# Two layers of attention and routed experts on one Trainium2 core: new step tables, four token buffers, and the first run's copies at other steps

## The chip, the core and the metric

The kernel runs on one core of one Trainium2 chip. Five engines work side by side: TensorE (PE, with its weight loads as PEld), VectorE (DVE), ScalarE (ACT), GpSimd (POOL) and SyncE (SP, which here only issues transfers). They meet through semaphores alone. The metric is the device time of one launch in microseconds (us); lower is better.

## The reference

There are 8 sequences of 1024 tokens with 256 features. Two layers follow each other. Each normalises, and adds causal attention with 16 heads of 16 and a mixture of 8 experts of which two work on each token:

```
x  = L0_attn_x                                   # (8, 1024, 256)
xn = layernorm(x)
x  = x + attn0(xn) + moe0(xn)     # moe0: relu(xn W1 + b1) W2 + b2, 2 of 8 experts, weights = raw scores
xn = layernorm(x)
x  = x + attn1(xn) + moe1(xn)     # moe1: xn We + be, 2 of 8 experts, softmax gates made to sum to 1
```

In both layers attention is softmax(q k / 4) v under a causal mask, and its result is multiplied by Wo (layer 1 adds bo). All of it is float32.

## The kernel before

**Runs and steps.** A run is one sequence in one layer; there are 16. They alternate between two sequences: runs 0 and 1 are layer 0, runs 2 and 3 are layer 1, 4 and 5 layer 0 again, and so on. A run's attention is cut into 48 units: 8 sets (4 groups of heads, for the first and then the second half of the queries), of 4 key tiles for the first half and 8 for the second. One unit is one *step*. Every engine executes the same list of steps, each its own part, and stays together with the others by semaphores alone; so an engine may be ahead by as much as the buffers allow.

**What a step holds for TensorE.** Always: four products of the next sets' queries and keys, of which VectorE takes row maxima (`maxima`, line 1087, bank `pmx`); four score products of the step's own unit (`scores`, line 1074, bank `pst`), which ScalarE exponentiates into `probs`; and the products of the unit before with v (`attend`, line 1137, bank `po`). GpSimd masks the units on the diagonal (`causal`, line 590). Every other step turns one tile of 128 tokens of the experts (`turn_tokens`, line 1095), and one or two steps later come its products (`hidden`, line 1106, layer 0 alone; `expert_out`, line 1121). There are 23 tiles in a run.

**What the tables place.** Everything else belongs to a certain step of a run, counted from the run's first unit: negative steps lie in the run before, so -9 is step 39 of it, and 52 is step 4 of the run after. `STATS` and `NORMALISE` are the layernorm on VectorE, `XT` and `VALUES` the transposes of xn and the v products, `PROJ` the eight query and key projections (line 1207), each with a split into three bf16 parts on ScalarE, VectorE (`split_projection`, line 988) and GpSimd (`low_parts`, line 596). `GATES` and `GATE_PLACES` hold the 28 pieces of the routing on VectorE; a place is a quarter of a step, counted from `GATES`. `SCATTER` writes the tokens to their experts' slots, two transfers a step by GpSimd (line 570); `TILE0` is the step at which the first expert tile is turned. `GATHER` and `COMBINE` fetch the experts' rows back (line 582) and add them to x (line 968). `Y` is the output projection (line 1176), which VectorE adds to x (`add_attention`, line 957). `STORE` and `LOAD_X` move x. `PACK0`, `ATTENTION1`, `PACK1`, `ORDER` and `CLEAR1` are done once, in the first run: copies of expert weights and loads of the second layer's on ScalarE's queue, reordering on VectorE, and the clearing of the second slot table, 2944 KB, on SP's queue.

**What sets the order.** The tables, in the order in which each engine's `step` function is written. `pmx` has four banks and `pst` three, used in turn: TensorE writes the next one only when the one that used it four (three) places before has been read. SP's queue is one list in program order too: while it waits for a semaphore, everything behind it waits:

```
            def load_tokens(q, t):
                m = tile_no_of(q, t)
                if t == 0:
                    sp.wait_ge(scattered, (q + 1) * NPICK * 16)
                if m >= XRING:
                    sp.wait_ge(st_full, st_done("tokens", *divmod(m - XRING, NTILE)))
```

The first tile of a run can thus be loaded only when all 16 scatter transfers have landed. Its weights (`load_weights`, line 500) come one step ahead of its turn in the same queue.

Of the kernel before, what the change touches and what calls it, by code (L numbers as in the profile page):

```python
# [31 lines left out]
CH = T // BANK  # L32
# [14 lines left out]
NR = NB * LAYERS  # L47


def layer(q):  # L50
    return q % (2 * LAYERS) // 2
# [10 lines left out]
NU = len(UNITS)  # L62
# [18 lines left out]

NTILE = 2 * T // P + E - 1
SLOTS = NTILE * P
XRING, WRING, YRING, GRING = 2, 3, 2, 8
QRING, KRING = 5, 3
W_OUT, W_BIAS, W_ALL = KD * D, 2 * KD * D, 2 * KD * D + KD
NPICK = 2 * NT


STATS = {0: (-43, -42), 1: (-37, -36)}  # L90
DEVIATIONS = {0: -41, 1: -35}
NORMALISE = {0: (-40, -39), 1: (-34, -33)}
XT = {(0, 0): -38, (0, 1): -37, (1, 0): -32, (1, 1): -31}
VALUES = (-36, -35, -34, -33, -30, -29, -28, -27)
GATES = -26
GATE_PLACES = [0, 2, 3] + list(range(8, 21)) + list(range(24, 36))
GATE_ROWS = GATES + 5
SCATTER = tuple(-18 + a // 2 for a in range(NPICK))
PROJ = {(0, 0): -26, (0, 1): -24, (0, 2): -18, (0, 3): -16, (1, 0): -10, (1, 1): -8, (1, 2): -2, (1, 3): 0}
LOAD_Q = (-19, -15, -11, -7, 1, 5, 13, 19)  # L100
LOAD_K = (-17, -13, -9, -3, -1, 9, 16, 25)
TILE0 = -7
GATHER = tuple(42 + a // 2 for a in range(NPICK))
COMBINE = tuple(a + 3 for a in GATHER)
OT = (18, 50)
Y = (23, 31, 53, 54)
STORE = (49, 55)
LOAD_X = (-45, -40)
END = max(STORE) + 1

PACK0, ATTENTION1, ORDER, PACK1, CLEAR1 = 4, 1, (-35, 10), 28, 2
BEGIN = min(STATS[0])


# [23 lines left out]
def tile_turned(g, later=0):  # L138

    q, s = divmod(g - later - TILE0, NU)  # L140
    return (q, s // 2) if 0 <= q < NR and s % 2 == 0 and s // 2 < NTILE else None


def tile_hidden(g):
# [76 lines left out]
def attention_moe_kernel(nc, A, out):  # L221
    ctx = ExitStack()
    with ctx:
# [106 lines left out]
        mx_read = sem("mx_read")  # L330
# [22 lines left out]
        combined = sem("combined")  # L353
# [23 lines left out]
        def mx_done(*key):  # L377
            return MX[key] + 1
# [31 lines left out]
        def _(sp):  # L410
# [96 lines left out]
            def step(g):  # L507
                if tile_out(g, 1):
                    store_tile(*tile_out(g, 1))
                if tile_turned(g, -2):  # L510
                    load_tokens(*tile_turned(g, -2))
                if tile_turned(g, -1):
                    load_weights(*tile_turned(g, -1))
                for n, q in at_step(g - 1, TURN):
                    load_maxima(q, n)
                for (c, n), q in at_step(g - 2, PROJ):
                    if n % 2:
                        store_parts(q, c, n // 2)
                for n, q in at_step(g, LOAD_Q):
                    load_q(q, n)  # L520
                for n, q in at_step(g, LOAD_K):
                    load_k(q, n)
                for c, q in at_step(g, STORE):
                    if layer(q) == LAYERS - 1:
                        store_x(q, c)
                for c, q in at_step(g, LOAD_X):
                    if q >= 2 and layer(q) == 0:
                        sp.wait_ge(x_stored[q % 2][c], 16 * (batch(q) // 2))
                        load_x(q, c)
# [262 lines left out]
        def _(dve):  # L792
# [6 lines left out]
            def statistics(q, c, half_chunk):  # L799
                ts = range(c * HT + half_chunk * 2, c * HT + half_chunk * 2 + 2)  # L800
                if half_chunk == 0:
                    if layer(q) == 0:
                        dve.wait_ge(x_loaded[q % 2][c], 16 * (batch(q) // 2 + 1))
                    elif c == 0:
                        dve.wait_ge(combined, (q - 2) * NPICK + NPICK // CH)
                    else:
                        dve.wait_ge(mx_read, mx_done("y", q - 2, 2 * CH - 1))
                for t in ts:
                    ins = dve.bn_stats(stats[:, t], x[:, q % 2, t])
                link(ins)  # L810
                for t in ts:
                    ins = dve.bn_aggr(mv[:, t], stats[:, t])
                if half_chunk:
                    ins.then_inc(stat_ready, 1)
# [135 lines left out]
                                  ALU.mult).then_inc(mx_read, 1)  # L950

            def add_attention(q, b):
                if b == 2:
                    dve.wait_ge(combined, (q + 1) * NPICK)
                ps = full("y", q, b)
                rows = x[:, q % 2, 2 * b:2 * b + 2].rearrange("p t d -> p (t d)")
                dve.tensor_tensor(rows, ps[:], rows, ALU.add).then_inc(mx_read, 1)

            def combine(q, a):

                m = q * NPICK + a
                dve.wait_ge(gathered[m % GRING], 16 * (m // GRING + 1))
                if a == 0:
                    dve.wait_ge(mx_read, mx_done("y", q, 1))
                if a % 2:
                    dve.wait_ge(combined, m)
                row = x[:, q % 2, a // 2]
                dve.scalar_tensor_tensor(out=row, in0=yk[:, m % GRING], scalar=gpick[:, q % 2, a:a + 1],  # L968
                                         in1=row, op0=ALU.mult, op1=ALU.add).then_inc(combined, 1)
# [339 lines left out]
```

## Time and profile before

| | |
|---|---|
| median of 3 runs | 3130.11 us (3129.80 to 3135.68) |
| the profiled execution's own time | 3130.27 us |
| its span, first to last instruction | 3128.5 us |
| TensorE busy | 2990.4 us, 96% of the span |
| VectorE busy | 2354.3 us, 75% |
| ScalarE busy | 1975.0 us, 63% |
| GpSimd busy | 1023.8 us, 33% |

The profile is that of one execution. Busy times count an instruction from its start to its end, and a matrix product's end is modelled, so TensorE at 96% is not TensorE at its peak. "Idle before" is the time for which an engine stood still ahead of an instruction; the name behind the arrow is what ended it.

### The profile page before, as it was taken

The page shows a single profiled execution, that of the slowest core. Times are in us where ns is not written, and L with a number is a line of the kernel's source. Part 1 is how long each engine was busy: PE and PEld are TensorE (multiplying, and loading weights), DVE is VectorE, ACT ScalarE, POOL GpSimd, SP SyncE. Part 2 cuts the span into 40 slices and gives each one's busy share as a digit, 9 for nine tenths or more (in the row PEclk, how much of TensorE's full clock was granted, in tenths as well). Part 3 has the DMA queues.
Part 4 walks back from the last instruction along what each step waited for, and adds up shares of the span by engine and source line. Part 5 has one row for each costly group of instructions (what it writes and reads, how often), then busy time and mean ns, then how long its engine had stood idle before and what let it go on. Part 6 is the DMA issues. An engine that isn't in the chain of part 4 may idle for free.

```text
span 3128.5 us, 61821 instructions
## 1 busy us (share of the span) xinstructions
PE 2990.4 (96%) x19056; PEld 1578.8 (50%) x19056; DVE 2354.3 (75%) x7245; ACT 1975.0 (63%) x4954; POOL 1023.8 (33%) x1244
## 2 busy tenths in 40 slices
PE   5799999999999999999999999999999999999998
PEld 3455554445455554544445555454545555544443
DVE  5676778787787777878777787778878778787774
ACT  2466666666666666666676666666666666666665
POOL 4115134151432414334151331514334142241512
PEclk7899999999999999999999999999999999999999
DMA  6767455373654635446374563636547365453642
GB/s 187 205 165 214 146 159 158 105 211 109 191 180 143 194 120 183 136 141 186 105 228 132 172 183 121 198 97 175 158 135 218 118 201 151 150 169 96 196 129 78
DMA packets 328101, 496.01 MB, mean 159 GB/s; under 512 B 56832, under 2 KB 242656, under 8 KB 327776
## 3 DMA queue, kind: packets, MB, share of 16 engines
q1 hardware_dynamic: 293536, 416.99, 45.1%
q0 software_dynamic: 24576, 67.14, 6.9%
q10 hardware_dynamic: 9664, 7.93, 0.9%
q8 instruction: 157, 2.57, 0.3%
q14 instruction: 168, 1.38, 0.2%
HBM read 344.19 MB, written 152.84 MB: 159 GB/s over the span
## 4 chain that ended last, share of the span: by engine, by line
PE 80%; DVE 9%; issue 3%; ACT 3%; DMA 3%; POOL 1%; SPq 0%; DVEq 0%; ACTq 0%; POOLq 0%
PE po L1137 16%; PE pmx L1087 15%; PE pst L1074 13%; PE pst L1121 10%; PE pmx L1207 6%; PE pst L1106 5%; PE pst L1218 4%; PE pmx L1176 4%; PE pst L1095 3%; DVE pmx L836 3%; DMA xg<-x_slots 2%; PE pmx L1155 2%; PE pst L1143 2%; DVE x L968 1%; ACT probs L679 1%
## 5 line engine op out<-in xcount | busy, mean ns | idle before, releaser
L679 ACT ACTIVATE probs<-pst 128x512 f32<-128x512 f32 (+3 forms) x3072 | 1402.4, 496 | 412.7 <-PE pst L1074 408.3
L590 POOL TENSOR_SCALAR_AFFINE_SELECT probs<-probs 128x512 f32<-128x512 f32 x512 | 326.6, 638 | 1745.7 <-ACT probs L679 1744.6
L832 DVE TENSOR_REDUCE rmax<-pmx 128x1 f32<-128x512 f32 x1024 | 668.9, 683 | 145.8 <-PE pmx L1087 137.2
L1074 PE MATMUL pst<-qs,k_first 98*128 98x512 bf16 (+3 forms) x2048 | 690.1, 342 | 8.4 <-ACT probs L679 4.2
L1087 PE MATMUL pmx<-k_first,qs 96*128 96x512 bf16 (+2 forms) x2048 | 670.9, 345 | 20.6 <-DVE rmax L836 6.5
L836 DVE CUSTOM_DVE_ANT_0 pmx<-pmx,mask,rmax 128x128 f32<-128x128 f32 (+3 forms) x1024 | 534.5, 555 | 178.3 <-PE pmx L1087 169.6
L1137 PE MATMUL po<-probs,v 128*32 128x512 f32 (+3 forms) x6144 | 658.4, 501 | 4.0 <-POOL probs L590 4.0
L836 DVE CUSTOM_DVE_ANT_0 pmx<-pmx,mask 128x128 f32<-128x128 f32 (+3 forms) x1024 | 482.2, 510 | 163.3 <-PE pmx L1087 156.1
L1087 PEld LDWEIGHTS pmx<-k_first,qs 96*128 96x128 bf16 x2048 | 199.5, 98 | 363.0 <-issue 129.4
L1087 PE MATMUL pmx<-k_second,qs 96*128 96x128 bf16 (+3 forms) x1024 | 305.1, 302 | 27.9 <-DVE otok L948 14.1
L1074 PE MATMUL pst<-qs,k_second 98*128 98x512 bf16 (+3 forms) x1024 | 301.5, 301 | 2.4 <-ACT probs L679 1.9
L1074 PEld LDWEIGHTS pst<-qs,k_first 98*128 98x128 bf16 x2048 | 200.0, 98 | 177.2 <-ACT probs L679 49.9
L836 DVE DVE_READ_ACCUMULATOR2_ANT rmax<- 128x1 f32 x2048 | 287.5, 140 | 0.0
L570 POOL DMA_INDIRECT x_slots<-xn,slot x256 | 250.3, 978 | 76.4 <-issue 68.1
L582 POOL DMA_INDIRECT yk<-y_slots,slot x256 | 250.3, 978 | 61.6 <-issue 43.4
L701 ACT ACTIVATE ys<-pst 128x256 f32<-128x256 f32 x368 | 142.6, 388 | 184.6 <-PE pst L1121 133.5
L1207 PE MATMUL pmx<-xnT,wqk 128*128 128x512 f32 x512 | 247.6, 606 | 8.3 <-DVE rmax L836 5.5
L684 ACT ACTIVATE xgT<-pst 128x256 f32<-128x256 f32 x368 | 142.8, 388 | 151.4 <-PE pst L1095 148.6
L1137 PEld LDWEIGHTS po<-probs,v 128*32 128x32 f32 x6144 | 121.2, 108 | 219.6 <-issue 172.1
L596 POOL TENSOR_TENSOR parts<-rest,parts 128x512 bf16<-128x512 f32 x128 | 150.9, 1179 | 204.2 <-ACT parts L723 204.1
L1106 PE MATMUL pst<-xgT,wt 128*128 128x128 f32 x1472 | 197.0, 277 | 6.3 <-DMA wt<-in_b 6.1
L1121 PE MATMUL pst<-wt,hT 128*128 128x256 f32 x736 | 197.2, 390 | 3.2 <-ACT probs L679 3.2
(121 smaller groups left out, 3342.8 us busy)
## 6 DMA issues: line engine op xcount, KB each, us to landing
wt<-w_tiles SPq DMA_DIRECT2D x161, 513.0 KB
qk_parts<-parts SPq DMA_DIRECT2D x256, 192.0 KB
xg<-x_slots SPq DMA_DIRECT2D x368, 128.0 KB
y_slots<-ys SPq DMA_DIRECT2D x368, 128.0 KB
wt<-w_tiles SPq DMA_DIRECT2D x184, 256.0 KB
qs<-qk_parts SPq DMA_DIRECT2D x128, 192.0 KB
qs<-qk_parts SPq DMA_DIRECT2D x128, 128.0 KB
k_first<-qk_parts SPq DMA_DIRECT2D x64, 192.0 KB, 3.0
```

Of the source, the lines that this page charges most:

```text
L570: pool.indirect_dma_start(out=xg_dram[q % 2], out_offset=bass.IndirectOffsetOnAxis(ap=slot[:, q % 2, a:a + 1], axis=0), in_=xn[:, a // 2], ...
L582: pool.indirect_dma_start(out=yk[:, m % GRING], out_offset=None, in_=y_dram[q % 2], in_offset=bass.IndirectOffsetOnAxis(ap=slot[:, q % 2, ...
L590: pool.affine_select(out=tri, in_=tri, compare_op=ALU.is_ge, fill=0.0, base=0, pattern=[[0, GH], [1, P]], channel_multiplier=-1).then_inc( ...
L679: act.activation(probs[:, u % 2, j, 0:w], ps[:, 0:w], ACT.Exp, scale=DH ** -0.5).then_inc(st_read, 1)
L832: dve.tensor_reduce(rmax0[:, col:col + 1], src, AX_X, ALU.max).then_inc(mx_read, 1)
L836: dve.tensor_tensor_reduce(out=src, in0=src, in1=mask[:, BANK - (b - a):BANK], op0=ALU.add, op1=ALU.max, scale=1.0, scalar=rmax0[:, col:co ...
L1074: pe.matmul(ps[:, 0:w], keys[0:SROWS, j, k % HT * P:(k % HT + 1) * P], qs[0:SROWS, set_no(q, n) % QRING, j, a:a + w], start=True, stop=Tru ...
L1087: pe.matmul(bk[:, 0:b - a], qs[0:STACK, set_no(q, n) % QRING, j, t % HT * P:(t % HT + 1) * P], keys[0:STACK, j, 0:b - a], start=True, stop ...
L1106: mm = pe.matmul(ps[:, j * P:(j + 1) * P], wt[:, m % WRING, a:a + P], xgT[:, m % 2, k], start=(k == 0), stop=(k == KD - 1))
L1121: mm = pe.matmul(ps[:, 0:D], src[:, m % 2, k], wt[:, m % WRING, a:a + D], start=(k == 0), stop=(k == KD - 1))
L1137: mm = pe.matmul(po[HS * j:HS * (j + 1), BANK - w:BANK], v[:, q % 2, k, col:col + HS], probs[:, u % 2, j, 0:w], start=(k == 0), stop=(u in ...
L1207: mm = pe.matmul(ps[:], wqk[l][:, m, k, tile * P:(tile + 1) * P], xnT[:, k, c * BANK:(c + 1) * BANK], start=(k == 0), stop=(k == KD - 1))
```

## The change

The tables are laid anew. The projections of the first two pairs come earlier and the last pair later (`PROJ`), the output projection moves from steps 23, 31, 53, 54 to 45, 47, 51, 52 (`Y`), and the routing starts one step earlier with other gaps between its pieces. Scatter moves by one step, the expert tiles and the gather by two. Four token buffers replace two; a tile is loaded four steps ahead of its turn, except that the first two of a run are loaded together two steps ahead of the first. The one-time copies of the first run move to later steps. The waits that keep x right follow the new order of `Y` and `COMBINE`.

```diff
-XRING, WRING, YRING, GRING = 2, 3, 2, 8
+XRING, WRING, YRING, GRING = 4, 3, 2, 8
...
-STATS = {0: (-43, -42), 1: (-37, -36)}
+STATS = {0: (-44, -42), 1: (-38, -37)}
...
-GATES = -26
-GATE_PLACES = [0, 2, 3] + list(range(8, 21)) + list(range(24, 36))
+GATES = -27
+GATE_PLACES = [0, 2, 3, 8, 9, 10, 11, 12, 14, 15, 16, 18, 19, 20, 21, 22] + list(range(24, 36))
-SCATTER = tuple(-18 + a // 2 for a in range(NPICK))
-PROJ = {(0, 0): -26, (0, 1): -24, (0, 2): -18, (0, 3): -16, (1, 0): -10, (1, 1): -8, (1, 2): -2, (1, 3): 0}
+SCATTER = tuple(-19 + a // 2 for a in range(NPICK))
+PROJ = {(0, 0): -32, (0, 1): -26, (0, 2): -24, (0, 3): -17, (1, 0): -13, (1, 1): -10, (1, 2): 5, (1, 3): 7}
...
-TILE0 = -7
-GATHER = tuple(42 + a // 2 for a in range(NPICK))
+TILE0 = -9
+GATHER = tuple(40 + a // 2 for a in range(NPICK))
...
-Y = (23, 31, 53, 54)
-STORE = (49, 55)
-LOAD_X = (-45, -40)
+Y = (45, 47, 51, 52)
+STORE = (48, 53)
+LOAD_X = (-46, -41)
...
-PACK0, ATTENTION1, ORDER, PACK1, CLEAR1 = 4, 1, (-35, 10), 28, 2
+PACK0, ATTENTION1, ORDER, PACK1, CLEAR1 = 8, 6, (-35, 12), 32, 14
...
+def tokens_due(g):
+
+    q, s = divmod(g + 2 - TILE0, NU)
+    ahead = [(q, 0), (q, 1)] if s == 0 and 0 <= q < NR else []
+    later = tile_turned(g, -4)
+    return ahead + ([later] if later and later[1] > 1 else [])
...
-                if tile_turned(g, -2):
-                    load_tokens(*tile_turned(g, -2))
+                for q, t in tokens_due(g):
+                    load_tokens(q, t)
...
-                        dve.wait_ge(combined, (q - 2) * NPICK + NPICK // CH)
+                        dve.wait_ge(mx_read, mx_done("y", q - 2, 1))
...
-                if b == 2:
-                    dve.wait_ge(combined, (q + 1) * NPICK)
+                dve.wait_ge(combined, q * NPICK + (b + 1) * NPICK // (2 * CH))
...
-                if a == 0:
-                    dve.wait_ge(mx_read, mx_done("y", q, 1))
```

The first place where the order of instructions matters is VectorE in steps 24 and 25 of a layer-1 run that is followed by another. `pmx` rows are maxima, `gs`, `cgt`, `cge` and `graw` belong to the routing, `rest` is a projection's split, and `osum` and `otok` end a set of attention. Before:

```order
L866 TENSOR_TENSOR cgt<-gs 128x512
L836 ISA pmx,rmax<-pmx,mask,rmax 128x128
L836 ISA rmax 128x1
L868 TENSOR_TENSOR cge<-gs 128x512
...
L870 TENSOR_TENSOR cge<-cge,earlier 128x512
...
L873 TENSOR_TENSOR cgt<-cgt,cge 128x512
L836 ISA pmx,rmax<-pmx,mask,rmax 128x512
L836 ISA rmax 128x1
L875 TENSOR_REDUCE graw<-cgt 128x64
L945 TENSOR_SCALAR osum<-pmx 128x16
```

And now, eight lines lower in the file:

```order
L874 TENSOR_TENSOR cgt<-gs 128x512
L844 ISA pmx,rmax<-pmx,mask,rmax 128x128
L844 ISA rmax 128x1
L876 TENSOR_TENSOR cge<-gs 128x512
...
L878 TENSOR_TENSOR cge<-cge,earlier 128x512
L993 TENSOR_TENSOR rest<-pmx,parts 128x512
L844 ISA pmx,rmax<-pmx,mask,rmax 128x512
L844 ISA rmax 128x1
L881 TENSOR_TENSOR cgt<-cgt,cge 128x512
...
L883 TENSOR_REDUCE graw<-cgt 128x64
```

Before, the four large pieces from `cge` to `graw` all stood in step 25, between one maximum each. Now the first three are in step 24, which has the projection `rest`, and only `graw` is left in step 25.

The second place is SP's queue around a run's first expert tile, where `xg` is a tile of tokens, `wt` its weights, `y_slots` a result, `qs` and `k_first` queries and keys, and `mT` the maxima. Names in brackets are the semaphores that a row waits for. Before, from step 39:

```order
L505 DMA y_slots<-ys 128x256 [waits st_read]
L478 DMA xg<-x_slots 128x256 [waits st_full,scattered]
L442 DMA k_first<-qk_parts 48x2048 [waits qk_stored1,st_read]
L442 DMA k_first<-qk_parts 32x2048
L442 DMA k_first<-qk_parts 16x2048
L492 TENSOR_LOAD expert [waits st_full,w_packed1,experts_ready]
L492 ISA x2
L500 ISA
L500 DMA wt<-w_tiles 128x512
```

And now, from step 37:

```order
L513 DMA y_slots<-ys 128x256 [waits st_read]
L486 DMA xg<-x_slots 128x256 [waits st_full,scattered]
L486 DMA xg<-x_slots 128x256 [waits st_full]
L478 DMA qs<-mT 1x16x128 [waits mx_read]
L478 DMA qs<-mT 1x16x128
L450 DMA qs<-qk_parts 48x2048 [waits qk_stored1,st_read]
L450 DMA qs<-qk_parts 32x2048
L450 DMA qs<-qk_parts 16x2048
L500 TENSOR_LOAD expert [waits st_full,w_packed1,experts_ready]
L500 ISA x2
L508 ISA
L508 DMA wt<-w_tiles 128x512
```

Behind the wait for the scatter there now stand a second tile, two rows of maxima and three of queries ahead of the weights, where three rows of keys stood before.

The third place is GpSimd at the end of a run's scatter. `probs` is a mask of the diagonal, `parts` the last part of a split and `x_slots` the scatter. Before, steps 36 and 37:

```order
L590 AFFINE_SELECT probs<-probs 128x4x128 [waits st_read]
L570 DMA x_slots<-xn,slot 2944x256 x2
```

And now the last of them, in step 36:

```order
L598 AFFINE_SELECT probs<-probs 128x4x128 [waits st_read]
L604 TENSOR_TENSOR parts<-rest,parts 128x512 [waits mid_ready]
L578 DMA x_slots<-xn,slot 2944x256 x2
```

The last two transfers are issued one step earlier, with the last part of a split ahead of them that was not there.

## Rows read from the trace of the kernel before

**Rows 1.** The page's part 1: busy us, share of the span, instructions.

```profile
PE 2990.4 (96%) x19056; PEld 1578.8 (50%) x19056; DVE 2354.3 (75%) x7245; ACT 1975.0 (63%) x4954; POOL 1023.8 (33%) x1244
```

**Rows 2.** Waits of TensorE from 300 to 3090 us: total us, times, longest.

```profile
PE pmx L1087 <- DVE rmax L836: 18.0, 35, 1.3
PE pmx L1087 <- DVE otok L948: 15.8, 22, 0.9
PE pst L1095 <- DMA xg<-x_slots: 7.8, 9, 1.7
PE pmx L1207 <- DVE rmax L836: 5.3, 16, 0.4
```

**Rows 3.** Timeline of TensorE in run 6, step 26: start, us, instruction, [idle before].

```profile
1361.14 0.34 PE L1087 MATMUL pmx<-k_second,qs 96*128 96x384 bf16 x1 [1.28 <-DVE rmax L836]
```

**Rows 4.** Groups of VectorE by line: busy us, mean ns of one.

```profile
L873 DVE TENSOR_TENSOR cgt<-cgt,cge 128x512 f32<-128x512 f32 x16 | 15.7, 984 | 0.0
...
L875 DVE TENSOR_REDUCE graw<-cgt 128x64 f32<-128x512 f32 x16 | 10.9, 681 | 0.0
```

**Rows 5.** Timeline of TensorE in run 6, step 0.

```profile
1259.66 1.95 PE L1207 MATMUL pmx<-xnT,wqk 128*128 128x512 f32 x4 [0.40 <-DVE rmax L836]
```

**Rows 6.** Timeline of TensorE in run 6: first rows of steps 37 to 40, and one product.

```profile
1402.53 0.44 PE L1095 MATMUL pst<-ident,xg 128*128 128x128 f32 x2
...
1405.11 0.23 PE L1087 MATMUL pmx<-k_first,qs 96*128 96x128 bf16 x1
...
1407.73 1.03 PE L1121 MATMUL pst<-wt,xgT 128*128 128x256 f32 x4
...
1409.58 0.23 PE L1087 MATMUL pmx<-k_first,qs 96*128 96x128 bf16 x1
...
1411.04 0.23 PE L1087 MATMUL pmx<-k_first,qs 96*128 96x128 bf16 x1
```

**Rows 7.** Timeline of GpSimd in run 6, steps 36 to 40.

```profile
1402.37 0.64 POOL L590 TENSOR_SCALAR_AFFINE_SELECT probs<-probs 128x512 f32<-128x512 f32 x1 [1.68 <-ACT probs L679]
...
1407.52 0.96 POOL L570 DMA_INDIRECT x_slots<-xn,slot  x1 [0.30 <-issue]
...
1411.93 1.15 POOL L596 TENSOR_TENSOR parts<-rest,parts 128x512 bf16<-128x512 f32 x1
```

**Rows 8.** Timeline of SP's queue in run 6, steps 39 to 41: issue, us until the next.

```profile
1409.94 0.34 SPq L478 DMA_DIRECT2D xg<-x_slots  x1
1410.38 1.30 SPq L442 DMA_DIRECT2D k_first<-qk_parts  x3
1412.53 0.36 SPq L500 DMA_DIRECT2D wt<-w_tiles  x1
...
1416.03 1.18 SPq L470 DMA_DIRECT2D qs<-mT  x2
1417.31 1.45 SPq L442 DMA_DIRECT2D qs<-qk_parts  x3
```

**Rows 9.** Chain that ended last, before step 0 of run 0: start, us, what.

```profile
64.52 2.09 DMA xg<-x_slots
```

**Rows 10.** The page's part 6 and the list of transfers: KB each, median us to landing.

```profile
x<-in_x SPq DMA_DIRECT2D x16, 512.0 KB, 5.3
...
x_slots<-yk SPq DMA_DIRECT2D x2, 2944.0 KB, 15.7
```

**Rows 11.** Timeline of TensorE in run 0, steps 5 and 37.

```profile
122.06 0.69 PE L1095 MATMUL pst<-ident,xg 128*128 128x128 f32 x2 [9.61 <-DMA xg<-x_slots]
...
261.85 0.69 PE L1095 MATMUL pst<-ident,xg 128*128 128x128 f32 x2 [2.65 <-DMA xg<-x_slots]
```

**Rows 12.** Stretches in run 0 and all of run 6: us, busy by engine, PEclk the granted clock, DMA share.

```profile
104.60:129.30 24.70, 12.37 (x56) 6.75 (x52) 7.14 (x17) 6.00 (x14) 1.90 (x3) 0.65 0.83 248
261.50:268.30 6.80, 6.45 (x22) 2.94 (x22) 2.23 (x8) 2.60 (x6) 1.71 (x3) 0.50 0.75 218
1257.60:1437.30 179.70, 174.24 (x1104) 86.97 (x1107) 145.75 (x457) 117.08 (x288) 63.27 (x77) 1.00 0.50 145
```

More of the change, by code:

```diff
@@ L87 @@
 NPICK = 2 * NT
-STATS = {0: (-43, -42), 1: (-37, -36)}
[L91 to L94, printed above, removed]
-GATES = -26
-GATE_PLACES = [0, 2, 3] + list(range(8, 21)) + list(range(24, 36))
+STATS = {0: (-44, -42), 1: (-38, -37)}
+DEVIATIONS = {0: -41, 1: -36}
+NORMALISE = {0: (-40, -39), 1: (-35, -34)}
+XT = {(0, 0): -38, (0, 1): -37, (1, 0): -33, (1, 1): -32}
+VALUES = (-36, -35, -34, -33, -31, -30, -29, -28)
+GATES = -27
+GATE_PLACES = [0, 2, 3, 8, 9, 10, 11, 12, 14, 15, 16, 18, 19, 20, 21, 22] + list(range(24, 36))
 GATE_ROWS = GATES + 5
-SCATTER = tuple(-18 + a // 2 for a in range(NPICK))
-PROJ = {(0, 0): -26, (0, 1): -24, (0, 2): -18, (0, 3): -16, (1, 0): -10, (1, 1): -8, (1, 2): -2, (1, 3): 0}
+SCATTER = tuple(-19 + a // 2 for a in range(NPICK))
+PROJ = {(0, 0): -32, (0, 1): -26, (0, 2): -24, (0, 3): -17, (1, 0): -13, (1, 1): -10, (1, 2): 5, (1, 3): 7}
 LOAD_Q = (-19, -15, -11, -7, 1, 5, 13, 19)
 LOAD_K = (-17, -13, -9, -3, -1, 9, 16, 25)
-TILE0 = -7
-GATHER = tuple(42 + a // 2 for a in range(NPICK))
+TILE0 = -9
+GATHER = tuple(40 + a // 2 for a in range(NPICK))
 COMBINE = tuple(a + 3 for a in GATHER)
 OT = (18, 50)
-Y = (23, 31, 53, 54)
-STORE = (49, 55)
-LOAD_X = (-45, -40)
+Y = (45, 47, 51, 52)
+STORE = (48, 53)
+LOAD_X = (-46, -41)
 END = max(STORE) + 1
-PACK0, ATTENTION1, ORDER, PACK1, CLEAR1 = 4, 1, (-35, 10), 28, 2
+PACK0, ATTENTION1, ORDER, PACK1, CLEAR1 = 8, 6, (-35, 12), 32, 14
 BEGIN = min(STATS[0])
```

## The prediction

> **What bounds the kernel now.** I first read the busy shares [rows 1]: TensorE works 2990.4 of 3128.5 us, and no other engine comes above 75%. So the time is TensorE's list of work plus what it waits for. The change takes no product away: both versions have 19056 matrix instructions, and it only deals them out anew over the 48 steps of a run. The question is therefore which of TensorE's waits go and which come.
>
> The second view is the list of what TensorE waited for between 300 and 3090 us, the steady part [rows 2]. Three rows end on VectorE: 18.0 us in 35 waits, 15.8 us in 22 and 5.3 us in 16, 39.1 us in 73. One ends on the transfer of an expert tile's tokens: 7.8 us in 9. The idle time is counted from a product's modelled end. In [rows 3] the product ahead started at about 1359.48 and would have let the next start 0.22 later; that one started at 1361.14, 1.44 late, and 1.28 is shown. I add 0.16 for each wait: VectorE's come to 51 us, the tokens' to 9.
>
> The third view is the timeline, to see where they lie. In step 26 TensorE waits 1.28 us [rows 3] and then up to 0.9 for `otok` [rows 2], because VectorE is still in step 25, where four large pieces of the routing stand, two of about 0.98 us and two of about 0.68; one of each kind is shown [rows 4]. In steps 0 to 5 the cause is smaller and repeated: there VectorE combines the experts' rows, adds the output projection and splits the last projection, and TensorE waits 0.40 here and a little there [rows 5].
>
> **What the change removes.** *VectorE's heap.* The four pieces and the two after them are spread from step 23 to 26, three of them into a step with a projection, in which TensorE has up to 1.95 us more to do [rows 5]. By the durations of [rows 4] step 25 loses 0.98 + 0.98 + 0.68, 2.6 us in all, and keeps 0.68. TensorE can run ahead by four banks, about one step; the rest of the heap, some 0.7 us in a layer-1 run, may still show. In steps 0 to 5 the output projection and the last two projections of a run change places, so that each addition stands beside 1.9 us of products, and the combines come two steps earlier. I expect three quarters of the 51 us to go, 38; and shorter waits, which the list leaves out, to go with them, about a quarter of the same sum. I take 51, with 20 (only the heap's half) and 65 as bounds.
>
> *Token waits.* With four buffers a tile is asked for four steps ahead instead of two. Transfers of 128 KB take 2.09 us when nothing is in their way [rows 9] and two steps are some 7 us, so the 9 us of the steady part go for every tile but a run's first. I take 9; bounds 5 and 9.
>
> *The first run.* Steps 4 and 5 of run 0 take 24.70 us [rows 12], with one wait of 9.61 us for tokens [rows 11] that were queued behind the clearing of 2944 KB, which takes 15.7 us to land [rows 10]. TensorE was busy for 12.37 of them at a granted clock of 0.65, which is 8.0 at full clock; 17 us are lost. At step 14 the clearing meets steps of 4 to 5 us, four of them to its landing, and tokens that were asked for four steps ahead; only the weights of one tile, asked for behind it, can be late. I leave 1.5 us of the 17 (bounds 0 and 8). At step 37 of run 0 a wait of 2.65 us for tokens [rows 11] is followed by 6.80 us at a granted clock of 0.50 [rows 12], the lower of its two levels, 1.2 GHz; TensorE was busy for 6.45 of them, and at full clock that work takes about half, so 3.0 are lost, 5.6 with the wait. Both go with the deeper buffers. Against this, tiles now begin two steps earlier, and until step 0 of run 0 one more tile must pass through SP's queue one after the other; the output of the routing is ready about 1.5 us sooner, since fewer splits stand ahead of it. I take 2 us of loss (bounds -2 and 7). Together 15.5 + 5.6 - 2 = 19 us are gained. At the end the gather is over two steps sooner, but the last set's products end the chain: 1 us.
>
> **What the change adds.** The first tile of a run is the place against it. SP may load it only when all 16 scatters have landed. I count from the start of step 37, at 1402.53 [rows 6]. GpSimd's mask of step 36 starts 0.16 before that, as it waits for the exponentials [rows 7]. Today two masks and four scatters follow; the last scatter is issued at 1407.52, and SP's token load follows at 1409.94, 2.42 later [rows 7, 8]. Afterwards the last two scatters belong to step 36 and follow its mask directly, but with a split of 1.15 us in between: 0.64 + 1.15 + 0.16 + 0.96 + 0.30 - 0.16 = 3.1 us to the last issue, 5.5 to the token load, 7.6 until it lands.
>
> TensorE wants it at step 39, no longer 41. Step 37 was 2.58 us and loses a turn of about 0.3; step 38 was 4.47 and loses an expert product of 0.87 (1.03 with its end) [rows 6]. So step 39 begins at 2.3 + 3.6 = 5.9 us, and TensorE waits 1.7. In a layer-0 run these steps are about 1.1 us longer and it waits 0.6.
>
> The weights are worse. Behind the token load SP's queue now holds a second tile (0.44), two rows of maxima (1.28 with the gap), three of queries (1.45 and 0.1) and the read of the expert's number (0.85 from the end of the keys' rows to the weights' issue), by [rows 8]: with the first 0.44 itself the weights are issued 4.5 us after the first tokens, where it was 2.6. Their landing has no row. The nearest are 128 KB in 2.09 us [rows 9] and 512 KB in 5.3 [rows 10]; between them I take 3 us for layer 1's 256 KB and 4 for layer 0's 513 KB. After the tokens land, step 39 takes 1.46 + 0.3 [rows 6]. Layer 0 needs the weights 0.4 us into step 40, 4.3 us after the token load was issued, and has them after 8.5: 4.2 us. Layer 1 needs them behind the fourth maximum, 5.4 after, and has them after 7.5: 2.1.
>
> So the turn from one run to the next costs 1.7 + 2.1 = 3.8 us (layer 1 to 1, four times), 1.7 + 4.2 = 5.9 (1 to 0, three times), 0.6 + 4.4 = 5.0 (0 to 0, four times; a result's store stands ahead too) and 0.6 + 2.3 = 2.9 (0 to 1, four times): 64 us over 15 turns. Some small waits in steps 39 to 41 vanish in them; I take 60, bounds 25 and 80. Nothing covers this, since TensorE executes its list in order. GpSimd's masks, VectorE and ScalarE are caught up by then, and the stores and keys queued behind on SP have two steps or more.
>
> The new waits of VectorE cost nothing: an addition of the output projection now waits for combines that stand at least one step ahead of it in VectorE's own list, so they have run when it comes; behind it only maxima are queued, and if a gathered row came late, TensorE would wait as it does for `otok` today, at most 0.9 us [rows 2]. `STORE` and `LOAD_X` keep their distance to each other and to the statistics.
>
> A wait of this length can also bring the clock down. Run 6, with its wait of 1.28 us, had a clock of 1.00 throughout; the wait of 2.65 us in run 0 was followed by the 6.80 us at half [rows 3, 11, 12]. The Trainium skill, "TensorE: Matmul & The Clock Gate", section "HAM oscillation — how this bites in real kernels", says that a transfer wait which returns in every pass of a loop lets the clock fall anew in every pass. Worked out from the row alone, a fall costs 3.0 us; I count 5 us in all, some two falls, and leave the rest to a rival.
>
> **The sum.** Against the profiled execution's 3130.27 us (the median of the runs is 3130.11, the same): -51 - 9 - 19 - 1 + 60 + 5 = -15, so 3115 us. One large gain and one large loss nearly cancel, and the first run decides.
>
> **The rivals.** *First: the first tile comes in time.* Then 60 and 5 drop out: 3050 us. For it speaks that today this load is never waited for; against it that the chain above is made of rows with nothing spare, and that it would need the scatters 3 to 5 us earlier. *Second, on the other side: the clock falls at every first tile.* Fifteen falls of 3.0 us are 45 instead of 5: 3155 us, slower. For it speaks the row of run 0, against it run 6, whose shorter waits left the clock at 1.00 [rows 12]. It decides where the falls cost over 1.8 us a turn, 27 in all, instead of 5. By the page's rule it is this one that would come. *Third: VectorE's heap only moves.* Step 23 is now short for TensorE, since its output projection is gone, while up to four pieces of routing were put into it. If VectorE starts step 24 late, it stays late to step 26, and of the 51 us only 20 go: 3146 us. Against it: step 24 has a projection to catch up beside. *Fourth: the change does nothing,* as TensorE is busy 96%: 3130 us; the rows with waits speak against it, and I count it with the likeliest case's upper end.
>
> **How the numbers follow.** Chances: 0.54 for the likeliest, with a range of its own of 3098 to 3132 us; 0.16 for the first rival, 0.20 for the second, 0.10 for the third. The range for 8 in 10 goes from 3048 to 3152: it takes in about half of the first rival, half of the second and the third. A measurement of this kernel can tell about 0.2%, 6 us, from no change. Faster by more: three quarters of the likeliest and the whole first rival, 0.60. Within 0.2%: 0.17. Slower: 0.23.
>
> **What would show it.** In the profile after: no wait of TensorE over 1 us in step 26 and no tail of waits in steps 0 to 3; no wait of 9.61 us in run 0; but 15 times, just behind the last scatter, a wait of TensorE for `xg` of 0.5 to 2 us and within 3 us of it one for `wt` of 2 to 4.5 us. If the waits for `wt` are absent, the scatter or SP's queue was faster than I worked out, and the time is near 3050. If the granted clock is below 0.95 over a whole run, it is the second rival; if step 26 still waits, the third.

## The result, and the profile after

The changed kernel takes 3204.14 us (median of 8 runs, 3193.21 to 3206.14) against 3129.57 us for the kernel before (8 runs, 3123.56 to 3135.68): 1.0235 times as long, 95% interval 1.022 to 1.025. The prediction was 3115 us: the direction was wrong, and the range missed it. The profiled execution took 3199.24 us with a span of 3197.4.

The page's first part of the changed kernel: busy us, share of the span, instructions, to be held against [rows 1].

```profile
PE 3010.7 (94%) x19056; PEld 1592.3 (50%) x19056; DVE 2367.0 (74%) x7245; ACT 1971.2 (62%) x4954; POOL 1021.6 (32%) x1244
```

The same 19056 products keep TensorE busy 20.3 us longer than before, and it stands idle for 3197.4 - 3010.7 = 186.7 us instead of 138.1, 48.6 more. Together that is the 68.9 us by which the span has grown. The first part goes with the granted clock, 0.977 in the mean where it was 0.986; the second is waits. The list of TensorE's waits from 300 to 3160 us (total us, times, longest) says which, against [rows 2]:

```profile
PE pst L1111 <- DMA wt<-w_tiles: 23.8, 6, 4.8
PE pst L1100 <- DMA xg<-x_slots: 23.8, 14, 2.6
PE pst L1126 <- DMA wt<-w_tiles: 15.4, 10, 2.9
PE pmx L1092 <- DVE otok L956: 6.7, 15, 0.8
...
PE pmx L1212 <- DVE rmax L840: 5.9, 4, 1.5
PE pmx L1092 <- DVE rmax L840: 4.8, 11, 0.5
PE pmx L1092 <- DVE rmax L844: 3.8, 13, 0.7
...
PE pmx L1201 <- DVE gparts L904: 2.6, 4, 0.6
```

The first three rows belong to the turns from one run to the next: 23.8 us for the first tile's tokens, one wait in each of the 14 turns that lie in this stretch, and 39.2 us for weights, 63.0 in all. Of the weights, 36.9 us in 12 waits are the first tile's, in step 40; the other 2.3 in 4 are the third tile's, in step 44. All rows that end on VectorE, with the small ones that are not shown, fall from 43.7 to 26.7 us; the three large ones of before, 39.1 us, stand in [rows 2].

One turn shows the first tile as it went, from run 6 to run 7. GpSimd, SP's queue, then TensorE (start, us, instruction, [idle before]), to be held against [rows 6 to 8]:

```profile
1432.94 0.64 POOL L598 TENSOR_SCALAR_AFFINE_SELECT probs<-probs 128x512 f32<-128x512 f32 x1 [3.55 <-ACT probs L687]
1433.54 1.16 POOL L604 TENSOR_TENSOR parts<-rest,parts 128x512 bf16<-128x512 f32 x1
...
1436.14 0.96 POOL L578 DMA_INDIRECT x_slots<-xn,slot  x1 [0.30 <-issue]
```

```profile
1439.53 0.81 SPq L486 DMA_DIRECT2D xg<-x_slots  x2
...
1444.01 0.37 SPq L508 DMA_DIRECT2D wt<-w_tiles  x1
```

```profile
1441.55 0.69 PE L1100 MATMUL pst<-ident,xg 128*128 128x128 f32 x2 [2.51 <-DMA xg<-x_slots]
...
1447.00 1.49 PE L1126 MATMUL pst<-wt,xgT 128*128 128x256 f32 x4
```

From the mask to the last scatter it is 3.20 us, from there to the token load 3.39, and the tokens are there 2.0 later; the weights are asked for 4.48 behind the tokens. TensorE does not wait for them here, because what follows the first wait runs at the lower clock: the product of 1447.00 takes 1.49 us where it was 1.03 in [rows 6]. The granted clock (PEclk, the last but two of each row) of this stretch, and of the same steps in the turns of runs 8 and 9:

```profile
1441.10:1447.90 6.80, 6.35 (x28) 3.35 (x29) 5.26 (x18) 3.54 (x9) 3.33 (x4) 0.50 0.65 185
...
1833.60:1840.40 6.80, 4.82 (x23) 2.92 (x23) 1.94 (x7) 2.23 (x5) 5.00 (x6) 0.50 1.03 303
2034.30:2044.50 10.20, 7.90 (x61) 4.01 (x61) 7.66 (x29) 6.58 (x17) 5.95 (x7) 1.00 0.77 218
```

In 11 of the 15 turns part of the steps 39 to 41 ran at 0.50, 1.2 GHz; in the other four, as in the last row, the waits left the clock at 1.00. The second row is the turn from run 8 to run 9, layer 0 to layer 0, where the weights cost most:

```profile
1828.39 0.44 PE L1100 MATMUL pst<-ident,xg 128*128 128x128 f32 x2 [1.36 <-DMA xg<-x_slots]
...
1835.58 2.08 PE L1111 MATMUL pst<-xgT,wt 128*128 128x128 f32 x8 [4.83 <-DMA wt<-w_tiles]
```

The first run gained nothing. The first product of run 1, before and after:

```profile
304.55 0.23 PE L1087 MATMUL pmx<-k_first,qs 96*128 96x128 bf16 x1
```

```profile
308.34 0.23 PE L1092 MATMUL pmx<-k_first,qs 96*128 96x128 bf16 x1
```

TensorE's waits of the changed kernel up to 300 us tell why: the wait of 9.61 us in step 5 [rows 11] is gone, but one of 14.9 for run 0's first tile (4.35 before) and seven for its weights (three, 6.1 us, before) stand in its place.

```profile
PE pst L1100 <- DMA xg<-x_slots: 17.9, 2, 14.9
PE pst L1111 <- DMA wt<-in_b: 14.7, 7, 3.7
```

### The profile page after: what moved, and what is told of

Same layout as the page of the kernel before. It is cut to its first block, busy times and chain, and to the rows that moved or that the text cites. A ratio compares the mean times of both kernels' runs of the same rounds, so it can differ in the third digit from the quotient of the medians.

```text
span 3197.4 us, 61855 instructions
## 1 busy us (share of the span) xinstructions
PE 3010.7 (94%) x19056; PEld 1592.3 (50%) x19056; DVE 2367.0 (74%) x7245; ACT 1971.2 (62%) x4954; POOL 1021.6 (32%) x1244
## 4 chain that ended last, share of the span: by engine, by line
PE 74%; DVE 8%; ACT 5%; DMA 5%; issue 3%; SPq 2%; POOL 2%; DVEq 0%; ACTq 0%; POOLq 0%
PE po L1142 15%; PE pmx L1092 13%; PE pst L1079 12%; PE pst L1126 9%; PE pmx L1212 6%; PE pst L1111 5%; PE pst L1223 4%; PE pmx L1181 3%; PE pst L1100 3%; DVE pmx L844 3%; ACT probs L687 3%; DMA wt<-w_tiles 2%; PE pst L1148 2%; PE pmx L1160 2%; DMA wt<-in_b 1%
## 5 line engine op out<-in xcount | busy, mean ns | idle before, releaser
L1079 PE MATMUL pst<-qs,k_first 98*128 98x512 bf16 (+3 forms) x2048 | 699.1, 347 | 10.5 <-ACT probs L687 6.1
L1092 PE MATMUL pmx<-k_second,qs 96*128 96x128 bf16 (+3 forms) x1024 | 305.1, 302 | 10.9 <-DVE otok L956 4.1
L1111 PE MATMUL pst<-xgT,wt 128*128 128x128 f32 x1472 | 204.2, 283 | 41.7 <-DMA wt<-w_tiles 26.8
L1111 PEld LDWEIGHTS pst<-xgT,wt 128*128 128x128 f32 x1472 | 195.0, 198 | 59.3 <-DMA wt<-w_tiles 31.3
```

The costliest lines, as they stand in the source:

```text
L1079: pe.matmul(ps[:, 0:w], keys[0:SROWS, j, k % HT * P:(k % HT + 1) * P], qs[0:SROWS, set_no(q, n) % QRING, j, a:a + w], start=True, stop=Tru ...
L1092: pe.matmul(bk[:, 0:b - a], qs[0:STACK, set_no(q, n) % QRING, j, t % HT * P:(t % HT + 1) * P], keys[0:STACK, j, 0:b - a], start=True, stop ...
L1111: mm = pe.matmul(ps[:, j * P:(j + 1) * P], wt[:, m % WRING, a:a + P], xgT[:, m % 2, k], start=(k == 0), stop=(k == KD - 1))
```

## The experiments

My theory after the result: (A) the first tile costs some 95 us of waits and of clock behind them; (B) the gains were there, but small, since each removed wait uncovered the next. The rivals: the scatter itself is slow, the lower clock has another cause, or VectorE's new places are simply worse. Each run was timed in five rounds beside the kernel before; the ratio is to that kernel, with its 95% interval.

| run | median us | ratio |
|---|---|---|
| changed kernel, weights ahead of the tokens | 3167.86 | 1.0119 (1.0102 to 1.0137) |
| changed kernel, three scatters a step | 3113.32 | 0.9940 (0.9926 to 0.9954) |
| kernel before, four buffers | 3126.66 | 0.9986 (0.9977 to 0.9996) |
| the same, and the first run's new steps | 3120.03 | 0.9964 (0.9952 to 0.9976) |
| three scatters, all weights two steps ahead | 3085.12 | 0.9858 (0.9840 to 0.9875) |
| the same, routing respaced | 3075.32 | 0.9828 (0.9812 to 0.9843) |
| tile two steps later, weights two ahead | 3089.19 | 0.9874 (0.9856 to 0.9892) |
| the same, three scatters, routing respaced | 3079.48 | 0.9841 (0.9825 to 0.9857) |
| routing respaced, old steps of the first run | 3081.30 | 0.9854 (0.9839 to 0.9869) |
| routing respaced, two buffers | 3103.59 | 0.9930 (0.9916 to 0.9943) |
| routing respaced's tables, old routing | 3108.51 | 0.9940 (0.9926 to 0.9953) |
| routing respaced, old last projections | 3063.10 | 0.9797 (0.9784 to 0.9811) |

**The first tile: its weights.**

```diff
+                first = tile_turned(g, -2)
+                if first and first[1] == 0:
+                    load_weights(*first)
                 for q, t in tokens_due(g):
                     load_tokens(q, t)
-                if tile_turned(g, -1):
+                if tile_turned(g, -1) and tile_turned(g, -1)[1]:
                     load_weights(*tile_turned(g, -1))
```

> The changed kernel, but the weights of a run's first expert tile stand ahead of its tokens in SP's queue, one step earlier; nothing else moves. Theory (the weights are late because they are queued behind the wait for the scatter, and every long wait is followed by a stretch at half clock): of the 39.2 us in 16 waits for wt after 300 us less than 5 are left, the waits for xg stay near 24 us in 14, the granted clock rises from 0.977 to about 0.984, and the time falls by 35 for the waits and 20 for the clock, to 3150 us. Rival one (the tokens are the cause of all of it; what is waited for behind them only changes its name): 3185 us or more. Rival two (the clock does not hang on these waits): 3168 us with the clock still at 0.977.

3167.86 us. The waits from 300 to 3090 us, and SP's queue in the turn from run 8 to run 9 (issue, us until the next):

```profile
PE pst L1103 <- DMA xg<-x_slots: 24.9, 14, 2.6
PE pst L1129 <- DMA wt<-w_tiles: 12.1, 7, 2.7
PE pst L1114 <- DMA wt<-w_tiles: 10.4, 7, 3.3
```

```profile
1804.19 0.79 SPq L486 DMA_DIRECT2D xg<-x_slots  x2
...
1812.15 3.08 SPq L440 DMA_DIRECT2D qk_parts<-parts  x4
...
1820.49 0.37 SPq L508 DMA_DIRECT2D wt<-w_tiles  x1
```

The time is that of rival two, but not for its reason: the clock rose to 0.986, as the theory had it, and of the 39 us of weight waits only 17 went. Those of the first tile are gone; 21.4 us now stand in step 44, for the third tile, where it had been 2.3. SP has not caught up 16 us after the wait for the scatter let it go; whichever load stands there is late. TensorE was busy 2990.1 us, 20.6 less than in the changed kernel, with the waits for tokens as long as before; the run gains 36 us in all.

**The first tile: the scatter.**

```diff
-SCATTER = tuple(-19 + a // 2 for a in range(NPICK))
+SCATTER = tuple(-19 + a // 3 for a in range(NPICK))
```

> The changed kernel with three scatter transfers a step instead of two, so that the last is issued in step 34 and no longer in step 36; nothing else moves. Theory (the first tile of a run is wanted before its last scatter has landed, and that costs the waits of 63 us after 300 us and the clock behind them): both waits go, steps 32 to 44 lose what they gained, about 95 us, and the time is 3109 us, below the kernel before, at a granted clock of 0.986. Rival one (the scatter lands late whenever it is issued, or GpSimd's masks come late behind three transfers): 3185 us or more. Rival two (the waits go, but the lower clock has another cause): 3140 us at 0.977.

3113.32 us, as the theory said. The page's first part, and the only wait for a transfer left from 300 to 3090 us:

```profile
PE 2983.2 (96%) x19056; PEld 1577.4 (51%) x19056; DVE 2357.6 (76%) x7245; ACT 1968.5 (63%) x4954; POOL 1024.0 (33%) x1244
```

```profile
PE pst L1111 <- DMA wt<-w_tiles: 9.6, 9, 1.8
```

One line takes 91 us away. In the profiled executions the span falls by 85.0: 27.5 of TensorE's busy time at an unchanged list of products, which is the clock (0.977 to 0.990), and 57.5 of idle time, which is the waits. Both rivals fall. What is left, 17 us under the kernel before, is what the rest of the change is worth here.

**The gains, one by one on the kernel before.** First the four buffers with `tokens_due`, then with them the line of the first run (`PACK0` to `CLEAR1`), as in the change.

> The kernel before with the four token buffers alone, tiles loaded four steps ahead and the first two of a run two steps ahead of the first. Theory: the waits for tokens of the steady part (9 us) and the one in step 37 of run 0 with its stretch at half clock (5.6 us) go: 3115 us. Rival one (the tokens of step 5 of run 0 now stand ahead of the clearing too, and its 9.6 us go as well): 3105 us. Rival two (what TensorE no longer waits for tokens it waits for something else): 3129 us.

> The kernel before with the four token buffers and the first run's housekeeping at its new steps. Theory (by run 0 of the changed kernel, where the wait of 9.6 us is gone but seven waits for run 0's weights take 14.7 us beside the packing): 5 us less than with the buffers alone, 3110 us. Rival one (the prediction: the stretch behind the clearing goes for nothing): 15 us less than with the buffers alone, 3100 us. Rival two (the packing and the clearing at their new steps cost more than the stretch they replace): 3120 us or more.

4 us, nearer to rival two than to the theory, and 7 more, where the theory had 5: 3120 us is rival two's number only because the buffers had brought so little, as the copies did gain. With the buffers alone the tokens of step 5 of run 0 stand ahead of the clearing, but the weights behind it; TensorE with four buffers, run 0, step 6:

```profile
124.84 2.07 PE L1114 MATMUL pst<-xgT,wt 128*128 128x128 f32 x8 [7.48 <-DMA wt<-in_b]
```

So the stall of 9.61 us went from tokens to weights.

**Weights two steps ahead, and the routing.** In place of the line that loads weights one step ahead:

```diff
+                if tile_turned(g, -2):
+                    load_weights(*tile_turned(g, -2))
                 for q, t in tokens_due(g):
                     load_tokens(q, t)
-                if tile_turned(g, -1):
-                    load_weights(*tile_turned(g, -1))
```

> Three scatters a step as in the run with three scatters, and besides each tile's weights are asked for two steps ahead of its turn instead of one. Theory (what is left of the waits for wt, 9.6 us after 300 us and 16.7 us in run 0, is asked for too late, not too slow to come): they go for the most part, and the time is some 18 us below the 3113 us of three scatters alone, 3095 us. Rival (in run 0 the transfers share the path with packing and clearing and come no earlier): 3107 us, with the waits for in_b as before.

3085.12 us, 28 below three scatters alone, more than expected. Up to 300 us it waits for run 0's weights twice instead of seven times (16.7 us with three scatters alone):

```profile
PE pst L1111 <- DMA wt<-in_b: 3.4, 2, 1.9
```

Then the routing, to match the steps in which TensorE has a projection:

```diff
-GATE_PLACES = [0, 2, 3, 8, 9, 10, 11, 12, 14, 15, 16, 18, 19, 20, 21, 22] + list(range(24, 36))
-GATE_ROWS = GATES + 5
-SCATTER = tuple(-19 + a // 3 for a in range(NPICK))
+GATE_PLACES = [0, 1, 2, 5, 6, 7, 7, 12, 14, 15, 17, 19, 20, 21, 23, 24, 28, 29, 29, 30, 30, 31, 32, 33, 34, 35, 36, 37]
+GATE_ROWS = GATES + 6
+SCATTER = tuple(-18 + a // 3 for a in range(NPICK))
...
-                for _, q in at_step(g, [GATES + 1]):
+                for _, q in at_step(g, [GATES]):
```

> As the run with weights two steps ahead, but the pieces of the routing on VectorE stand so that none is in step 23, which has no projection any more, its first six are in steps 21 and 22, three large ones in step 24, one in 25, and the rows from them are fetched one step later, the scatter too. Theory (of VectorE's waits in steps 24 to 26 and 30 the cause is the heap in step 23, where VectorE has 1.4 us more to do than TensorE in a layer-1 run): the lateness of 40 us in steps 22 to 31 falls to 20, and the time to 20 us below that run. Rival (the routing is too much for these steps however it is dealt out): within 5 us of it.

Half of what was expected, 10 us. And the reverse, the places of the kernel before (`GATES` -26 and its `GATE_PLACES`) in the same kernel:

> The run with the respaced routing, but with the routing at the places that it had in the kernel before (four large pieces in step 25), beside the changed kernel's projections. Theory (the changed kernel's places only carried the heap from step 25 to 23 and 24, worth nothing): as the run with weights two steps ahead, 3085 us, with steps 22 to 31 late by about 40 us. Rival one (the prediction: the old places are worse by 20 to 25 us): 3108 us. Rival two (the projections were the cause, not the places): 3076 us.

3108.51 us: the first rival, 33 us above the respaced routing and 23 above the change's own places. VectorE's rows in the list of TensorE's waits, first with the respaced routing, then with the old places:

```profile
PE pmx L1092 <- DVE otok L956: 5.3, 15, 0.4
...
PE pmx L1092 <- DVE rmax L840: 2.4, 9, 0.5
```

```profile
PE pmx L1092 <- DVE otok L956: 15.8, 22, 0.9
PE pmx L1092 <- DVE rmax L844: 14.1, 18, 1.3
...
PE pmx L1212 <- DVE rmax L840: 4.3, 7, 0.6
```

The old places bring back the very waits of [rows 2], now without an output projection in step 23 to follow them. So the new places are worth what rival one names for the heap, and the rest of the change had taken most of it away. TensorE's idle time in steps 22 to 31 of runs 2 to 14 shows both: 28.0 us before, 33.8 with the old places in the new tables, 26.0 in the changed kernel, 12.9 with the routing respaced.

**The tile two steps later.** `TILE0` -7, `GATHER` from 42, `Y` (46, 48, 51, 52), `STORE` (49, 53), the weights two ahead; then with three scatters and the respaced routing.

> The changed kernel with the first tile of a run turned in step 41 again, two steps later, gather, combine, output projection and store moved along, two scatters a step as in the changed kernel, and weights asked for two steps ahead. Theory (the two steps were all that the first tile lacked): no wait for xg or wt of the first tile, and in the first run, too, two more steps are done before the wait for the scatter, so 4 to 6 us less than the run with three scatters and weights two steps ahead: 3090 us. Rival (the combines now lie beside the output projection again, and steps 0 to 4 wait for VectorE as in the kernel before): 3105 us.

> The run with the tile two steps later, with the routing of the other run and three scatters a step. Theory: both gains add, 3070 us. Rival (the scatter, now begun a step later, is late again for the first tile): 3100 us or more.

3089.19 us, as the theory had it, and 3079.48, 9 us above its theory: the routing and the third scatter brought 10 us together, not 20. The first tile comes in time in this way too, and the wait for the scatter ahead of run 0 is 7.5 us in place of 15.6. But TensorE waits for VectorE's maxima again, 6.3 us ahead of a turn of the next maxima and 5.3 ahead of the output projection (0.2 with the earlier tile), and each kernel is 4 us behind its twin with the earlier tile (the first one's twin has three scatters a step).

**What else of the change is worth how much.** All three from the kernel with the respaced routing: the first run's steps of before; `XRING` 2 with loads two steps ahead; and

```diff
-PROJ = {..., (1, 2): 5, (1, 3): 7}
+PROJ = {..., (1, 2): -2, (1, 3): 0}
-Y = (45, 47, 51, 52)
+Y = (45, 47, 53, 54)
```

with `STORE` (48, 55) and `LOAD_X` (-46, -40).

> The run with the respaced routing, but the first run's housekeeping at its old steps: clearing after step 2, packing from step 4. Theory (the clearing stops the weights that are queued behind it, whatever the token buffers; at its new step it does not, as the weights now come two steps ahead): 9 us slower than that run, 3084 us, with waits for wt in steps 5 to 8 of run 0. Rival one (the prediction's full term): 15 us slower, 3090 us. Rival two (with four buffers and early weights the step of the clearing does not matter): 3075 us.

> The run with the respaced routing, but with two token buffers, each tile asked for two steps ahead. Theory (the prediction's terms, 9 us for the steady part and 5.6 us at the end of run 0): 12 us slower, 3087 us, with waits for xg spread over the run. Rival one (four buffers are worth the 4 us that they brought to the kernel before): 3079 us. Rival two (the waits return and each lowers the clock): 3100 us.

> The run with the respaced routing, but with the last two projections of a run in steps 46 and 0 and the last two output projections in steps 53 and 54, as in the kernel before (its last store and load one or two steps later for it). Theory (this half of VectorE's term was right: each addition of the output projection now stands beside products of TensorE, and it is this that took 22 us of lateness out of steps 45 to 8): 18 us slower, 3093 us. Rival (the combines, which come two steps earlier and stay so here, did it): 3079 us or less.

The first run's steps are worth 6 us there, less than either figure. The four buffers are worth 28 us, more than any: with two, the waits for `xg` come back in the first 300 us (the second row) and after (the first). Of the 13 later ones ten stand in step 43, for a run's third tile, and three ahead of it, for the first two; the theory had them spread over the run.

```profile
PE pst L1100 <- DMA xg<-x_slots: 14.6, 13, 2.6
```

```profile
PE pst L1100 <- DMA xg<-x_slots: 29.1, 9, 13.8
```

The last projections and output projections surprised me: back at their old steps the kernel is 12 us faster, not 18 slower, and at 3063.10 us the fastest of all, 2.0% under the kernel before. The page's first part of it:

```profile
PE 2968.1 (97%) x19056; PEld 1573.3 (51%) x19056; DVE 2348.9 (77%) x7245; ACT 1972.9 (65%) x4954; POOL 1023.1 (33%) x1244
```

Its waits for `otok` are 2.7 us in 7 instead of 5.3 in 15. So it was not the additions beside longer products that relieved steps 45 to 8. The rival, that the earlier combines did it, foresaw the direction, but no run moved the combines alone.

## Why the prediction was wrong, step by step

| term | predicted | measured | from |
|---|---|---|---|
| first tiles: waits | +60 | +63 | waits for `xg` and `wt` after 300 us |
| first tiles: clock | +5 | +27.5 | busy time, changed kernel against three scatters |
| waits for VectorE | -51 | -17 | 43.7 to 26.7 us, all rows that end on VectorE |
| tokens, steady part | -9 | -8 | no wait for `xg` left but one a turn |
| first run | -19 | +4 | first product of run 1 |
| end | -1 | -3 | from run 15's first product on |

The measured terms add to 66.5 of the 68.9 us; they overlap a little, since the turn out of run 0 counts in the first run and in the clock. Waits for ScalarE, for which the prediction has no term, grew from 6.7 to 13.5 us. Between the forecast and the profiled execution lie 84 us; three terms make most of it, VectorE's (34), the first run's (23) and the clock's (22.5).

*The first tile's waits were worked out nearly as they came, in place and in sum.* The chain of scatter, load and weights came out within a microsecond at each link: 3.20 us from mask to last scatter (3.1 from the start of step 37 and 0.16 ahead of it forecast), weights 4.5 us behind the tokens in the one turn and 4.95 in the other (4.5), 4.37 us until layer 0's weights were used (4). The longest miss is the link from the last scatter to the token load, 3.39 against 2.42 in the turn shown; in ten of the 15 turns it was 2.4. The waits for tokens of layer-0 runs were 1.3 to 1.7 us, where I had 0.6: there GpSimd's mask of step 36 starts 0.62 behind the start of step 37 (1820.65 against 1820.03 in run 8), not 0.16 ahead of it. In three turns in which the clock fell the wait for the weights shrank to 0.7 us or to nothing.

*The clock term failed.* I counted two falls and left the rest to the second rival; there were 11 in 15 turns. [Rows 3, 12] had shown that one wait of 1.28 us leaves the clock alone; I took that as evidence for a turn in which two waits come close together. The same trace had it the other way too: step 26 of run 14 has nearly the same wait, with one of 0.94 us for `otok` behind it as in run 6, and a stretch just behind both ran at 0.50:

```profile
2877.56 0.34 PE L1087 MATMUL pmx<-k_second,qs 96*128 96x384 bf16 x1 [1.29 <-DVE rmax L836]
```

```profile
2879.60:2882.90 3.30, 3.30 (x13) 0.84 (x11) 2.58 (x12) 0.96 (x2) 0.00 (x0) 0.50 0.20 69
```

The wait of 2.65 us in run 0 [rows 11] was the nearer row, and it was followed by the lower level. The price is about 1.8 us a turn (27.5 over 15) or 2.5 a fall, not the 3.0 of my rival; but it is the rival's case, over 27 us in all, if barely. Its sign, a clock below 0.95 over a whole run, did not come: run 0 had 0.95, run 3 0.96. The Trainium skill ("TensorE: Matmul & The Clock Gate", section "HAM oscillation — how this bites in real kernels") says that waits for transfers which return in each pass lower the clock anew in each. The trace agrees in 11 turns of 15.

*VectorE's term failed in the step "three quarters of the 51 us to go".* The three rows that it started from leave out two more that end on VectorE, 4.4 us in 11 waits. I counted what the new places take out of step 25, and not what moving the output projection out of steps 23 and 31, and the projections around it, takes from TensorE's side of the same steps. The run with the old routing shows that side: the same waits as before, and in steps 22 to 31 idle time of 33.8 us instead of 28.0. With the new places it came down to 26.0, so the heap was hardly smaller than before the change; what was gained lies in steps 45 to 8, 21.7 to 10.9 us of idle time in the same runs. This is the third rival, "VectorE's heap only moves", and I gave it 0.10. That the new steps of the last projections and output projections gain anything was wrong as well; they cost 12 us in the kernel where they were undone.

*The first run's term failed in "only the weights of one tile, asked for behind it, can be late".* Run 0's weights were waited for 14.7 us in seven places: 9.3 in three up to step 0, just behind the wait for the scatter, and 5.4 in four from step 12 on, beside the packing. Asked for a step earlier, with three scatters, they cost 3.4, and the first product of run 1 comes at 284.78 us, 19.8 earlier than in the kernel before, as much as the term had counted; but the copies' new steps are only 5 of it (285.70 against 290.50 with the old ones, both with the routing respaced). That the prelude loses to the scatter was 6 us rather than 2 (step 0 of run 0 starts at 95.79 us, before at 89.73): run 0's first tile waits 14.91 us, with two steps less behind TensorE.

*The token term was right in the size of the waits, not in the time that they are worth.* On the kernel before the buffers brought 4 us, where the same figures gave 15. In run 0 the weights took over the wait; and in steps 45 to 8 of runs 2 to 14, where most of the 7.8 us of the steady part lay, idle time fell only from 21.7 to 20.2 us. So the buffers and the first run were counted as if what lay behind the wait they remove were on time. For the same reason my first rival would have missed too: with the first tile in time it had 3050 us, and the kernel with three scatters takes 3113.

Once held by the scatter, SP stays late for 16 us; I had stopped following it at the first tile's weights: "the stores and keys queued behind on SP have two steps or more". The run with the weights ahead shows the third tile's weights waiting in its place. The Trainium skill ("DMA: Bandwidth & Descriptors", section "Anatomy of one DMA — SWDGE (gpsimd) path") says that a wait for a semaphore is held on the sequencer which issues the transfer, and not by the engine that carries it. SP's rows agree: behind the load that waited, the next six were issued back to back.

Two things stay open. The clock's 27.5 us are not cleanly divided between the two waits: 20.6 went when the first tile's weights came in time and its tokens still did not, which speaks for the weights, but in that run other weights were late. And the output projections moved from 23 and 31 to 45 and 47 were never undone alone, nor were the first two pairs of projections, so which of them fed the heap is not shown. In the chances, three quarters of 0.54 and 0.16 make 0.57 for "faster by more", not 0.60.

## What to carry to other kernels

When a table moves a consumer earlier, follow the whole chain that must come before it, and then the queue behind that chain until it has caught up. Price a new wait that returns with its clock: here 63 us of waits cost another 27.5 of slower work. And when work is moved off one engine's busy step, ask what was moved off the other engine's in the same step: a heap is late against what stands beside it, not by itself.

## What the runs showed of the hardware

Three indirect scatters a step instead of two make none of them longer, 978 ns in the mean against 977, and in that run's list of TensorE's waits none ends on GpSimd. They were not free, though. The last part of a split stands behind them on GpSimd, SP waits for that part, and the load of the weights stands behind it in SP's list. In run 5 SP waits 3.6 us for the part (1198 to 1212 us), and TensorE 1.64 for the weights at 1216.17. The sums for SP; the first row is with three scatters, the second with two:

```profile
SPq L440 <- POOL parts L604: 99.3, 52, 14.3
```

```profile
SPq L440 <- POOL parts L604: 55.5, 33, 10.5
```

Of the nine waits for weights that three scatters left after 300 us, seven, 7.3 us, stand in step 36, where the kernel with two has none; with the weights asked for two steps ahead they went.

Waits of a similar size were not alike for the clock: in the turn of run 6 one wait of 2.51 us stood before a stretch at 0.50, while the turn of run 9, with two of 1.44 and 2.19 us, ran on at 1.00.
